# A two-layer graph network on one core: one gather tile of 32 as single-row copies, and products made a block ahead

### Which function is being tuned?

```python
edge_index = jnp.stack([src, dst])
# layer 0
msg = relu(x[src] + edge_attr_32 @ We + be)
h = x + segment_sum(msg, dst)
h = relu(h @ W1 + b1) @ W2 + b2
h = relu((h - mean) * rsqrt(var + eps) * gamma + beta)      # mean, var over the nodes
x = layernorm(x + h)
# layer 1
w = relu(edge_attr_17 @ V1.T + c1) @ V2.T + c2
agg = segment_sum(w * x[src], dst)
x = layernorm(x + relu(x @ Ws.T + bs + agg @ Wn.T + bn))
```

### What was edited?

One gather of the 32 in a round (the last tile of the third block) is no longer made by GpSimd. Its 128 rows are copied by 128 DMAs of one row (384 bytes) each, 72 issued by SyncE and 56 by ScalarE, in seven parts spread over the round, into a tile gx of its own; each DMA takes its byte address from a register loaded out of a table that is prepared at the start. VectorE joins that tile from gx. TensorE makes edge products one block earlier against the aggregation (in layer 1 the hidden units two blocks earlier), ScalarE's stages move ahead alike, VectorE writes the one-hot into one of two buffers, still in eight instructions, and adds a block's window after the next block's join. SyncE issues the stores of finished chunks at another place in the round, and waits for them to land later. The chunk's middle product uses another PSUM bank's space than before.

```diff
+    ROW_U = RING // 2
+    ROW_J = TILES - 1
+    ROW_BYTES = D * 4
+    SP_PARTS = (16, 20, 20, 16)
+    ACT_PARTS = (20, 20, 16)
+    SP_ROWS, ACT_ROWS = sum(SP_PARTS), sum(ACT_PARTS)
+    assert SP_ROWS + ACT_ROWS == P
...
+        spare = sb("spare", [P, N + WINDOW])
+        aggB = spare[0:D, :]
+        row_tbl = spare[D:D + 1, 0:ROUNDS * P].bitcast(i32)
...
+        rel = sb("rel", [P, 2, TILES])
+        onehot = sb("onehot", [P, 2, TILES, WINDOW])
+        gx = sb("gx", [P, D])
+        gx_bytes = gx[:, :].bitcast(u8)
+        row_src = sb("row_src", [P, 2, P], i32)
...
+        class SingleRows:
+
+
+
+            def __init__(self, eng, name, first, parts, landed, waited):
+                self.eng, self.name, self.first, self.parts, self.landed, self.waited = eng, name, first, parts, landed, waited
+                self.issued = 0
+
+            def issue(self, table, layer, r, part):
+
+                if part == 0 and not (isinstance(r, int) and layer * ROUNDS + r == 0):
+                    self.eng.wait_ge(gx_free, r + layer * ROUNDS)
+                    self.eng.sem_inc(self.waited, 1)
+                before, count = self.first + sum(self.parts[:part]), self.parts[part]
+                self.issued += 1
+                at = [self.eng.alloc_register(f"{self.name}_row{self.issued}_{n}") for n in range(count)]
+                self.eng.load(at, row_tbl[0:1, ds(r * P + before, count)])
+                for k in range(count):
+                    self.eng.dma_start(gx_bytes[before + k:before + k + 1, :], table[:, ds(self.eng.snap(at[k], True, min_val=0, max_val=(N - 1) * ROW_BYTES), ROW_BYTES)]
+                                       ).then_inc(self.landed[part], 16)
+
+        def bytes_of(table):
+            return table.rearrange("(o n) d -> o (n d)", o=1).bitcast(u8)
...
+            for m in range(2):
+                nb = len(range(ROW_U, BLK_B if m else BLK_A, RING))
+                r0 = m * (BLK_A // RING)
+                sp.wait_ge(row_src_cast, m + 1)
+                sp.dma_start(row_tbl[0:1, r0 * P:(r0 + nb) * P].rearrange("o (b e) -> o b e", e=P),
+                             row_src[ROW_U:BLK_B if m else BLK_A:RING, m, :]).then_inc(row_tbl_in, 16)
...
@@ -396,9 +452,12 @@
                 def store(c):
                     sp.wait_ge(ck_yn_ready, c + 1)
                     store_chunk(out, c, ck_yn, ck_stored)
-                    sp.wait_ge(ck_stored, c * 32 + 32)
+                    sp.reg_add(stores, stores, 1)
+
+                def release():
+                    sp.wait_ge(ck_stored, sp.snap(stores, min_val=1, max_val=CHUNKS) * 32)
                     sp.sem_inc(ck_yn_free, 1)
-                    sp.reg_add(stores, stores, 1)
+                    sp.reg_add(released, released, 1)
...
@@ -409,15 +468,26 @@
                     for u in range(RING):
                         last = isinstance(t, int) and t == ROUNDS - 1 and u == RING - 1
                         load_edges(EA_LAST if last else t * (RING * P) + u * P, u, t * RING + (u + layer * BLOCKS))
+                        if not (isinstance(t, int) and t == 0):
+                            if layer and u == 1:
+                                store_if_behind()
+                            if u < RING - 1:
+                                single.issue(table_bytes, layer, t - 1, u + 1)
+                            if layer and u == 2:
+                                release_if_stored()
                     if layer == 0 and isinstance(t, int) and t == 0:
                         sp.wait_ge(meta_set, 3)
+                        sp.wait_ge(row_tbl_in, 32)
                     rounds.load(t, META_DUE)
                     sp.reg_mov(loaded, rounds.chunk)
                     with sp.If(rounds.due() >= rounds.next_chunk() + 1):
                         load(rounds.due_chunk())
                         rounds.chunk_done()
-                    if layer:
-                        store_if_behind()
+                    single.issue(table_bytes, layer, t, 0)
...
                 one_round(ROUNDS - 1)
+                for part in range(1, len(SP_PARTS)):
+                    single.issue(table_bytes, layer, ROUNDS - 1, part)
                 if layer:
                     sp.reg_mov(loaded, rounds.chunk)
                     store_if_behind()
+                    release_if_stored()
...
-                        for j in range(TILES):
+                        for j in range(TILES - (u == ROW_U)):
...
+            def features1(b, u, s):
+
                 for h in range(2):
                     pe.wait_ge(hT_ready, b * 2 + (RING + h + 1))
                     pe.wait_ge(joined, s * 2 + (RING + h - 1))
...
-                window(onehot).then_inc(agg_made, 1)
+                window(onehot[:, u % 2]).then_inc(agg_made, 1)
...
                 pe.wait_ge(ck_mid_ready, n + 1)
-                to = ps_ck_mid[0:D, 0:CHUNK]
...
-            def edges(layer, F, features, messages_ready):
+            def edges(layer, F, stages, messages_ready):
+
+
                 rounds.start_layer()
-                turn_edges(0, layer * BLOCKS, layer * ROUNDS, F)
-                features(0, 0, layer * BLOCKS)
-                turn_edges(1, layer * BLOCKS + 1, layer * ROUNDS, F)
+                ahead = len(stages)
+
+                def stage_of(t, u, n):
+
+                    v = u + n
+                    if isinstance(t, int) and t * RING + v >= BLOCKS:
+                        return
+                    s = t * RING + (v + layer * BLOCKS)
+                    if n == ahead + 1:
+                        turn_edges(v % RING, s, t + (layer * ROUNDS + v // RING), F)
+                    else:
+                        stages[ahead - n](t * RING + v, v % RING, s)
+
+                for v in range(ahead + 1):
+                    for n in range(1, ahead + 2):
+                        if v - ahead - 1 + n >= 0:
+                            stage_of(0, v - ahead - 1, n)
 
                 def one_round(t):
                     rounds.load(t)
                     for u in range(RING):
-                        final = isinstance(t, int)
                         s = t * RING + (u + layer * BLOCKS)
+                        for n in range(1, ahead + 2):
+                            stage_of(t, u, n)
                         aggregate(u, s, *rounds.reach(u), messages_ready)
-
-                        if not (final and u == RING - 1):
-                            features(t * RING + (u + 1), (u + 1) % RING, s + 1)
-                        if not (final and u >= RING - 2):
-                            turn_edges((u + 2) % RING, s + 2, t + (layer * ROUNDS + (u + 2) // RING), F)
 
...
+            single = SingleRows(act, "act", SP_ROWS, ACT_PARTS, gx_in_act, act_waited)
+
+            def edges(layer, table, ahead, turned, post, stages):
+
+
+
+                table = bytes_of(table)
                 rounds.start_layer()
-                with act.Fori(0, ROUNDS) as t:
+                for v in range(ahead):
+                    turned(v, v, v + layer * BLOCKS)
+                    if v < ahead - 1:
+                        post(v, v, v + layer * BLOCKS)
+
+                def one_round(t):
+                    first = isinstance(t, int) and t == 0
+                    final = isinstance(t, int) and t > 0
                     rounds.load(t, META_DUE)
                     for u in range(RING):
-                        one_block(t * RING + u, u, t * RING + (u + layer * BLOCKS))
                         if u in stages:
                             with act.If(rounds.due() >= rounds.next_chunk() + 1):
                                 c = rounds.due_chunk()
                                 stages[u](c, c + layer * CHUNKS)
                                 if u == max(stages):
                                     rounds.chunk_done()
+                        v = u + ahead
+                        if not (final and v >= RING):
+                            turned(t * RING + v, v % RING, t * RING + (v + layer * BLOCKS))
+                        v = u + ahead - 1
+                        if not (final and v >= RING):
+                            post(t * RING + v, v % RING, t * RING + (v + layer * BLOCKS))
+                        if u == ROW_U and not final:
+                            single.issue(table, layer, t + 1, 0)
+                        if u == ROW_U + 1 and not final:
+                            single.issue(table, layer, t + 1, 1)
+                        if first and u < 2:
+                            for part in ((0,), (1, 2))[u]:
+                                single.issue(table, layer, 0, part)
+                        if not first and u == 0:
+                            single.issue(table, layer, t, 2)
+                one_round(0)
+                with act.Fori(1, ROUNDS - 1) as t:
+                    one_round(t)
+                one_round(ROUNDS - 1)
...
-            def block0(b, u, s):
+            def turned0(b, u, s):
```

(188 more changed lines are left out.)

### Where does the old version spend its time?

How to read it: one execution, slowest core, us unless ns; L and a number is a source line. 1 busy time by engine, 2 the same in 40 slices (tenths; PEclk the granted TensorE clock), 3 DMA queues, 4 the chain that set the end, 5 groups by cost and what they waited for, 6 DMA issues and landing times.

```text
span 4019.5 us, 59570 instructions
## 1 busy us (share of the span) xinstructions
PE 2862.9 (71%) x15146; PEld 2384.5 (59%) x15147; DVE 1529.4 (38%) x6281; ACT 729.7 (18%) x1357; POOL 2998.7 (75%) x3227
## 2 busy tenths in 40 slices
PE   4656565666555655666578888887888888888787
PEld 3434443444444444444368877777777877888777
DVE  4333333333333333333443343333333333343333
ACT  3111111111111111111331111121112112211211
POOL 7777777777777777777567777777777777777776
PEclk9777767776777677777656667777777677666776
DMA  3222222222222222222232222222222222222221
GB/s 76 54 55 56 55 54 55 56 55 54 55 57 54 55 54 57 54 56 54 74 83 53 50 50 54 50 50 52 51 51 50 52 52 50 50 52 52 52 52 41
DMA packets 178094, 219.83 MB, mean 55 GB/s; under 512 B 61707, under 2 KB 127508, under 8 KB 178076
## 3 DMA queue, kind: packets, MB, share of 16 engines
q0 software_dynamic: 100352, 154.34, 19.1%
q1 hardware_dynamic: 77724, 65.27, 5.7%
HBM read 209.77 MB, written 9.60 MB: 55 GB/s over the span
## 4 chain that ended last, share of the span: by engine, by line
POOL 70%; issue 25%; PE 1%; DVE 1%; DMA 1%; POOLq 1%; ACT 1%; DVEq 0%; ACTq 0%; SPq 0%
POOL g L500 70%; DMA g<-in_x_dram,idx 1%; PE bank L609 1%; ACT shared L794 0%; POOLq L498 0%; POOLq L493 0%; PE bank L701 0%; POOLq L496 0%; DVE g L977 0%; ACT g L771 0%; DMA g<-x_rows,idx 0%; DMA shared<-in_src_dram 0%; DVE lnmv L1039 0%; ACT shared_f L807 0%; DVE reach L841 0%
## 5 line engine op out<-in xcount | busy, mean ns | idle before, releaser
L500 POOL DMA_INDIRECT g<-x_rows,idx x1568 | 1482.4, 945 | 480.8 <-issue 478.9
L500 POOL DMA_INDIRECT g<-in_x_dram,idx x1568 | 1482.1, 945 | 478.7 <-issue 475.6
L609 PE MATMUL bank<-onehot,g 128*96 128x96 f32 x6272 | 985.3, 324 | 1077.8 <-ACT g L771 766.2
L609 PEld LDWEIGHTS bank<-onehot,g 128*96 128x96 f32 x6272 | 867.9, 228 | 1245.3 <-ACT g L771 863.3
L977 DVE TENSOR_TENSOR g<-bank,g 128x384 f32<-128x384 f32 x784 | 432.0, 553 | 1342.9 <-DMA g<-in_x_dram,idx 621.1
L952 DVE TENSOR_SCALAR onehot<-iota_row,rel 128x96 f32<-128x96 f32 x3136 | 624.1, 291 | 14.1
L598 PE MATMUL bank<-V_s,hT 97*128 97x96 f32 x3136 | 549.1, 349 | 7.7
L590 PE MATMUL bank<-eaT,V_pad 68*96 68x128 f32 x3136 | 549.6, 350 | 0.5 <-ACT eaT L726 0.5
L598 PEld LDWEIGHTS bank<-V_s,hT 97*128 97x128 f32 x3136 | 530.6, 263 | 28.1 <-issue 27.9
L581 PE MATMUL bank<-We_diag,eaT 128*128 128x384 f32 x784 | 520.0, 762 | 0.0
L590 PEld LDWEIGHTS bank<-eaT,V_pad 68*96 68x96 f32 x3136 | 518.6, 226 | 1.1 <-ACT eaT L726 1.0
(11 more groups left out here) (95 smaller groups left out, 850.2 us busy)
## 6 DMA issues: line engine op xcount, KB each, us to landing
g<-in_x_dram,idx POOLq DMA_INDIRECT x1568
ea<-in_edge_attr_dram SPq DMA_DIRECT2D x196, 128.0 KB
g<-x_rows,idx POOLq DMA_INDIRECT x1568
ea<-in_edge_attr_dram SPq DMA_DIRECT2D x196, 68.0 KB
shared<-in_x_dram SPq DMA_DIRECT2D x25, 187.5 KB
ck_rows<-in_x_dram SPq DMA_DIRECT2D x25, 168.0 KB
x_rows<-shared_f SPq DMA_DIRECT2D x25, 168.0 KB
ck_rows<-x_rows SPq DMA_DIRECT2D x25, 168.0 KB
```

The lines of the kernel that those rows point to most:

```text
L500: nc.gpsimd.indirect_dma_start(out=g[:, u, j * D:(j + 1) * D], out_offset=None, in_=table[:, :], in_offset=bass.IndirectOffsetOnAxis(ap=id ...
L609: last = nc.tensor.matmul(ps_agg[0:D, 0:WINDOW], g[:, u, j * D:(j + 1) * D], of[:, j, :], start=(j == 0), stop=(j == TILES - 1))
```

### What were the times without the change?

| what | value |
|---|---|
| time, median of 3 runs | 4024.45 us (4024.42 to 4024.64) |
| span of the profiled execution (the profiled execution's own time) | 4019.5 us |
| POOL busy | 2998.7 us (75%) |
| PE busy / PE weight loads | 2862.9 us (71%) / 2384.5 us (59%) |
| DVE busy | 1529.4 us (38%) |
| ACT busy | 729.7 us (18%) |
| chain that ended last, by engine | POOL 70%, issue 25%, every other engine 1% or less |

### Faster or slower?

The edit saved 2.8% of the run time.

The changed kernel takes 3913.03 us (median, 3912.40 to 3913.98), the kernel before 4024.43 us in the same comparison: ratio 0.9723, 95% interval 0.9709 to 0.9737. The median fell by 111.4 us. The profiled execution's span went from 4019.5 to 3911.4 us.

A forecast was written before the change was run, and what follows sets the result against it. GpSimd's gathers were taken to bound both edge layers. From 4024.5 us, 122.6 us for 98 gathers came off and 12 us for a late first round was added: 3914 us, range 3896 to 4010.

The forecast's parts named there:

- 98 gathers fewer: Both layers, GpSimd: one gather less in each of 98 rounds takes 122.6 us off the path setting the end.
- GpSimd bounds both layers: Both edge layers: 3136 gathers at about 1.25 us each set the time, with under 5 us of waits in all.
- a single-row copy costs 0.42 us to issue: SyncE and ScalarE: estimated issue time of one row's DMA with its address from a register, 0.42 us.
- The 0.15 us that an address from a register was to add: Row copies: extra issue time over a fixed address, from 0.52 us against 0.37 us for the same store.
- SyncE's other work is 4 us a round: SyncE's round: some 4 us of loads, stores and branches besides 30 us for its 72 rows.
- 34 us a round: SyncE's round: 30 us for 72 row issues and some 4 us of other work.
- SyncE fits closely into GpSimd's 38.8 us a round: SyncE's 30 us of rows and some 4 us of other work fit into the shortened 38.8 us round, closely.
- The strongest way to the other side: SyncE: a row at 0.55 us makes rounds of 43.6 us, holding back joins, about 4380 us; slower given 0.21.
- ScalarE's issuing is hidden because products are made ahead: ScalarE: 24 us for 56 rows and 7.4 us other work fit the round; the four-block ring covers its pauses.
- The 12 us for a late first round of copies: First round: copies start late because the address table has to be ready, adding 12 us once.
- the forecast of 3914 us: Whole kernel: predicted time 3914 us, range 3896 to 4010; faster 0.74, the same 0.05, slower 0.21.

### Why was the prediction right?

The main cause of the gain is the number of gathers that GpSimd makes. It goes from one gather to the next in 1.25 us in both kernels, and it hardly waits for other engines (less than 5 us in all, and one stall of 3.7 us); 98 gathers fewer at 1.25 us are 122.5 us. With the new order but all 32 gathers of a round and no row copies the kernel took 4026.70 us (ratio 1.0012 to the kernel before); with the same order, 31 gathers and no row copies it took 3905.95 us on the same chip, 120.8 us less. The copies give little of that back: with them the kernel takes 3913.03 us, ratio 0.9723 to the kernel before, against 0.9713 without, and the intervals of the two overlap.

Point by point:

- That GpSimd bounds both layers, and still does at 31 gathers a round, held. Its gathers, busy and idle time together, went from 3924.0 to 3812.5 us.
- That a single-row copy costs 0.42 us to issue was too high: it takes 0.32 us. The 0.15 us that an address from a register was to add came out as 0.05 us beside the 0.27 us of a one-row DMA at a fixed address. That SyncE's other work is 4 us a round was too low: loading the addresses of its four parts takes 5.0 us, and with edge loads, chunk transfers, branches and the landing and join of the last rows some 11 us go to what is not the issuing of a row (34.4 - 72 x 0.32 = 11.4). The two errors cancel, by luck: 34 us a round were forecast, and where SyncE lags at the start of layer 1 its rounds measure 34.4 to 35.6 us.
- That SyncE fits closely into GpSimd's 38.8 us a round held as well: SyncE waits 358 us in all, 3.7 us a round, for gx to come free. With 24 more rows on it (96 instead of 72) the kernel took 4404.57 us, this wait falls to 9 us, SyncE's share of the chain that ended last is 77%, and a round takes 43 to 44 us. The strongest way to the other side, a row at 0.55 us, SyncE at 43.6 us a round and 4380 us in all, was thus a true mechanism at a wrong price for a row.
- That ScalarE's issuing is hidden because products are made ahead held. With the row copies but the old order the kernel took 5049.48 us: ScalarE issues for about 8 us between a block's relu and the next block's eaT copy, and TensorE and VectorE wait behind it. The ring of four block buffers alone doesn't hide it. The new order is worth nothing by itself (ratio 1.0012) and is what makes the copies affordable.
- The 12 us for a late first round of copies came out right in sum and wrong in place, so that the forecast of 3914 us is within 1 us of the measured time by luck. The median fell by 111.4 us, 11.1 less than the 122.5 us that 98 gathers are worth. The stall after the late first round is 3.7 us (idle times of 3.63 and 0.63 us where 0.3 us is usual). The rest lies elsewhere: by the profiled executions the gathers of the two layers, from first to last, fell by 111.4 us, 11.1 less than 122.5; 3.7 us are the stall and 7.4 us are spread over gathers that follow each other a little less closely (0.0024 us at each of 3038). In the kernel without the row copies the layers take 1900.8 and 1900.4 us, with them 1906.1 and 1902.1, so the copies account for 7 of the 11.1 us. Outside the gathers the profiled executions show 3.3 us more than before (103.2 us against 99.9); 2.5 us of it are there in both kernels without row copies too. That makes 108.1 us by the profiled executions; why the timed medians fell by 3.3 us more is not shown. What lengthens a gather by 1 to 2 ns in the new order is open.

The Trainium skill, in Perfetto Trace Analysis, section DMA Optimizations, says that balancing DMAs over the engines that can issue them may help when the making of descriptors, rather than the transfer, is the limit. The trace agrees here: the DMA engines were busy a quarter of the time (19.1% with GpSimd's packets and 5.7% with the others in the kernel before), GpSimd's gathers followed one another without waiting for another engine, and moving one tile in 32 to two other engines gave 2.8%. With 96 of the tile's 128 rows on SyncE and 32 on ScalarE (4404.57 us) the limit of that advice shows: the receiving engine became the slowest.

The Trainium skill, in Perfetto Trace Analysis, section DMA Instruction — SWDGE (GPSIMD), says that the recorded end of such a DMA is the end of making its descriptors and not of moving the data. The trace agrees: the last gather's record ends at 4000.00 us in the kernel before, and the join that waits for its rows starts at 4001.82 us.

```profile
3999.06 0.94 POOL L500 DMA_INDIRECT g<-x_rows,idx  x1 [0.30 <-issue]
...
4001.82 0.56 DVE L977 TENSOR_TENSOR g<-bank,g 128x384 f32<-128x384 f32 x1 [2.38 <-DMA g<-x_rows,idx]
```

So 945 ns is the price of GpSimd's time and not of the transfer, which is why taking a gather away pays nearly in full (120.8 of 122.5 us).

### What carries over to other kernels?

When one engine's issuing paces a loop, a share of its transfers can go to engines that only wait, even at a much worse price (here 128 issues of 0.32 us for one gather of 1.25 us), as long as each receiver's whole round, its address loads included, stays below the round it is to fit into (here 38.8 us: SyncE's 34.4 to 35.6 us fit, 43 to 44 us did not). Budget the receiver by its serial round and not by its busy share: the profile gave ScalarE 18%, and yet 8 us of issuing in its program order held up every stage behind it (5049.48 us) until the stages were moved ahead. An order that gains nothing alone may be the condition for a change that does.

### What was not expected of the hardware?

Loading addresses from SBUF into registers took 1.14 us for 16, 1.37 us for 20 and 1.59 us for 24 on SyncE, as long as issuing four to five rows. A one-row DMA with its address from a register was issued every 0.32 us. In the kernel before, 0.36 to 0.44 us pass from a 112-row store at a fixed address to the 13-row store behind it.
